# A four-layer sequence kernel: the first half's sampled attention woven in at every second slot of the second half's front, not at every fifth

### Which function is being tuned?

```python
x = x + L0_xattn(norm(x), ctx, ctx)          # 16 heads
x = x + L0_ffn(norm(x))
x = x + L1_xattn(norm(x), ctx)               # LSTM cell with attention, 64 steps in sequence
x = x + L1_ffn(norm(x))                      # norm 4, mixer of 8 experts (one picked) and a shared one
x = x + L2_xattn(norm(x), ctx, ctx)          # norm 5, mLSTM in parallel form, norm per head
x = x + L2_ffn(norm(x))                      # norm 6, quantised linear, convolution of 3 taps, linear
# L3_xattn, "sampled attention" (norm 7): each query samples 5 places of k and v per head
off = Qp @ Woff.T + boff                     # 16 heads x 5 offsets
ix = ((mod(ref + off + loc, len) / (key_len - 1) * 2) * key_len - 1) / 2
sk, sv = 0.5 * lerp(Kh, ix), 0.5 * lerp(Vh, ix)
ctx = einsum(softmax(Qh . sk / sqrt(8)), sv)
x = x + ctx @ Wo.T + bo
x = x + L3_ffn(norm(x))                      # norm 8, mixer of 8 experts, two picked
```

### What does the change do?

The slot of the sampled attention's unit s goes from 5s + 1 to 2s + 1. Its 20 units had slots 1 to 96, which is beside units 1 to 32 of the front; now they have slots 1 to 39, beside units 1 to 13, that is norm 4 (units 1 and 2) and the mixer (units 3 to 14). No instruction is added or taken away; only the order in the three engines' streams is another. The second half's sampled attention stays where it was.

```diff
         def sampled_slot(unit):
 
-            return 5 * (unit - AT["attn7"]) + 1
+            return 2 * (unit - AT["attn7"]) + 1
 
         def beside_slot(unit):
             return 3 * unit
 
 # unchanged, the caller on each engine (here TensorE):
             side_by_side((sampled_tensor(pe, 0), sampled_slot), (later_tensor(pe, 1), beside_slot))
             drain(sampled_tensor(pe, 1))
             drain(last_tensor(pe))
```

### What does the profiler show before the change?

How to read it: one execution, slowest core, us unless ns; L and a number is a source line. 1 busy time by engine, 2 the same in 40 slices (tenths; PEclk the granted TensorE clock), 3 DMA queues, 4 the chain that set the end, 5 groups by cost and what they waited for, 6 DMA issues and landing times.

```text
span 585.3 us, 17355 instructions; the slowest of 8 cores (575.0 to 585.3 us)
## 1 busy us (share of the span) xinstructions
PE 420.3 (72%) x7402; PEld 265.9 (45%) x7402; DVE 284.7 (49%) x1112; ACT 182.7 (31%) x596; POOL 35.5 (6%) x61
## 2 busy tenths in 40 slices
PE   3667876687768887678877984777698843464597
PEld 2555443353434443345543542443477722352366
DVE  1325546434455444565553545564545455334644
ACT  2044343443212222422234125323324333143011
POOL 1710006300020000000000000000000000000000
PEclk9977676667968999798995656677769555556889
DMA  8001322223320000000000000000000000000000
GB/s 239 12 2 38 79 88 62 62 63 77 108 64 2 3 2 3 3 2 3 2 2 2 1 3 2 2 1 3 1 0 3 1 1 0 1 2 1 1 1 9
DMA packets 3820, 13.92 MB, mean 24 GB/s; under 512 B 544, under 2 KB 672, under 8 KB 3488
## 3 DMA queue, kind: packets, MB, share of 16 engines
q1 hardware_dynamic: 3744, 12.82, 7.8%
HBM read 12.68 MB, written 0.13 MB: 22 GB/s over the span
## 4 chain that ended last, share of the span: by engine, by line
PE 50%; DVE 26%; ACT 16%; issue 6%; DMA 1%; DVEq 0%; SPq 0%; ACTq 0%
PE ps L625 9%; PE ps L631 4%; ACT l_p L697 4%; PE ps L643 4%; PE ps L804 4%; PE ps L663 3%; PE ps L813 3%; PE ps L791 3%; DVE l_pt L683 3%; ACT L165 3%; DVE l_nmax L680 2%; DVE ln_r L168 2%; PE ps L224 2%; DVE l_uv L674 2%; PE ps L617 2%
## 5 line engine op out<-in xcount | busy, mean ns | idle before, releaser
L625 PE MATMUL ps<-l_fill 128*128 128x384 bf16 x330 | 84.7, 394 | 1.6 <-DVE m_l L927 1.3
L625 PEld LDWEIGHTS ps<-l_fill 128*128 128x128 bf16 x330 | 30.6, 110 | 34.7 <-issue 23.9
L674 DVE SCALAR_TENSOR_TENSOR l_uv<-l_tt 128x64 f32<-128x64 f32 x64 | 16.0, 250 | 56.2 <-ACT l_tt L693 55.8
L699 ACT ACTIVATE l_attn<-l_yt 128x4 f32<-128x4 f32 x64 | 13.2, 205 | 86.2 <-DVE l_yt L689 86.2
L697 ACT ACTIVATE l_p<-ps,l_nmax 128x65 f32<-128x65 f32 x64 | 20.3, 317 | 56.9 <-DVE l_nmax L680 56.8
L643 PE MATMUL ps<-l_cq,l_hm 128*4 128x64 f32 x512 | 21.0, 239 | 23.4 <-DVE l_hm L679 23.2
L656 PE MATMUL ps<-l_sum,pack_lstm 128*4 128x1 f32 x512 | 13.7, 166 | 31.5 <-ACT l_p L697 31.3
L631 PE MATMUL ps<-pack_lstm,l_attn 128*4 128x128 f32 x504 | 31.1, 328 | 6.8 <-ACT l_attn L699 6.5
L617 PE MATMUL ps<-pack_lstm,xn 128*4 128x128 f32 x512 | 33.1, 342 | 0.0
L680 DVE TENSOR_REDUCE l_nmax<-ps 128x1 f32<-128x65 f32 x64 | 14.4, 225 | 36.5 <-PE ps L643 36.5
L168 DVE RECIPROCAL ln_r<-ln_r 128x132 f32<-128x132 f32 (+5 forms) x16 | 16.8, 1052 | 31.1 <-ACT ln_r L165 31.1
(11 more groups left out here) (311 smaller groups left out, 826.7 us busy)
## 6 DMA issues: line engine op xcount, KB each, us to landing
pack_moe<-in_moe SPq DMA_DIRECT2D x16, 433.0 KB, 3.5
pack_lstm<-in_lstm SPq DMA_DIRECT2D x1, 1586.5 KB, 13.7
pack_attn<-in_attn SPq DMA_DIRECT2D x1, 1048.5 KB, 8.6
pack_mid<-in_mid SPq DMA_DIRECT2D x2, 485.5 KB, 3.5
pack_mid<-in_mid SPq DMA_DIRECT2D x2, 485.0 KB, 3.6
pack_first<-in_first SPq DMA_DIRECT2D x1, 448.0 KB, 3.4
pack_ffn<-in_ffn SPq DMA_DIRECT2D x1, 402.5 KB, 9.7
out_x<-pack_first SPq DMA_DIRECT2D x1, 128.0 KB, 1.7
```

Source lines behind the costliest of these rows:

```text
L625: nc.tensor.matmul(ps[:, SC, 128:128 + FILL], l_fill16[:, 0:128], l_fill16[:, 0:FILL], start=True, stop=True)
```

### How long did it take before?

| | |
|---|---|
| time before, median of 3 runs | 586.66 us (585.77 to 587.26) |
| the profiled execution's own time | 586.85 us |
| its span on the slowest core (core 3) | 585.3 us |
| PE busy | 420.3 us (72%) |
| DVE busy | 284.7 us (49%) |
| ACT busy | 182.7 us (31%) |
| chain that ended last | PE 50%, DVE 26%, ACT 16%, issue 6% |

### What was expected?

The prediction took TensorE to bound the mixer and a half-clock, engine-hopping chain to bound the stages behind it. 10 us gained less 7 us given back made 3 us net: 583.3 us forecast, range 578.0 to 589.0 us.

### Faster or slower?

Run time went up by 1.4%.

| | before | after |
|---|---|---|
| median of 6 runs | 586.84 us (585.77 to 587.26) | 594.38 us (590.92 to 597.48) |
| ratio to before, 95% interval | | 1.0136 (1.0097 to 1.0175) |
| profiled execution / span of its slowest core | 586.85 / 585.3 us | 593.34 / 591.8 us (core 6) |
| spans of the eight cores | 575.0 to 585.3 us | 578.1 to 591.8 us |

The kernel became 7.5 us slower. On a second visit to the chip it measured 591.26 us (median of seven runs; an eighth, of 598.64 us, was a slow run and is left out, also from the ratio) against 586.89 us, ratio 1.0083 (1.0053 to 1.0112). So the size of the loss varies between 4.4 and 7.5 us; its sign does not.

A forecast was written before the change was run, and what follows sets the result against it.

The forecast's parts named there:

- 7 us given back in it: In the mixer: 3.5 us of TensorE work, 2.5 us of uncovered waits, 1 us of products held up by softmaxes.
- What bounds the two stretches: Second half's front: TensorE at full clock limits the mixer; norm 5 to norm 6 is an engine-hopping chain at half clock.
- Ten microseconds gained behind the mixer: Norm 5, mLSTM, head norm, norm 6: sampled pieces leave the chain; 10 us counted of about 12.0 us.
- The sum of sampled pieces in the chain, 12.0 us: Sampled attention's pieces standing in the chain between 448.5 and 487.5 us, about 12.0 us, some hiding other waits.
- Work added to TensorE, 3.5 us: In the mixer: five more spreads and six more samples, at 0.23 and 0.39 us, on a full TensorE.
- Waits added, 3.5 us: In the mixer: spreads waiting for the absolute value, 2.5 us; two more softmaxes on VectorE delaying products, 1 us.
- The clock: In the mixer: taken as full; staying at half longer appeared only in the slower case, mixer 13 us longer.
- strongest way to the slower side: Mixer: starved TensorE stays at half clock longer, units await softmax; 13 us longer, about 589.5 us; slower side's chance 0.20.
- Nothing changed behind the front: Stages after the second half's front: claimed to keep their time, leaving the net gain at 3 us.

### Why was the prediction wrong?

The forecast was 3 us faster (10 us gained behind the mixer, 7 us given back in it); the kernel became 7.5 us slower, 594.38 against 586.84 us, and 4.4 us slower on a second visit. The direction was wrong, and the time lay outside the range of 578 to 589 us. (The forecast's own sum, 3 us off the 586.66 us that it started from, gives 583.7 us and not the 583.3 us that it names; nothing hangs on it.)

**The main cause.** All of the sampled attention was put beside norm 4 and mixer, where TensorE was already full in the fast part (busy 11.26 of 11.80 us). In the packed stretch TensorE's clock rose late on half of the cores, and the kernel's time is that of the slowest core. Norm 4 and mixer grew from 31.6 to 43.4 us on the mean core (16 profiled cores of the changed kernel), while the mLSTM stage behind shrank from 31.5 to 24.2 us only: 4.5 us net loss on the mean core. The loss has two parts.

- *The clock, on half of the cores: nearly the whole loss.* On 8 of 16 profiled cores TensorE was granted 2.4 GHz only 24 or 31 us behind the start of the stretch instead of 12, which made it 43.8 or 47.3 us long, 3.5 or 7 us more than on the others. These cores needed 174.0 or 177.6 us from the end of the LSTM to the end of the kernel, against at most 169.3 us on any core before. In both profiles of the changed kernel the slowest core was one with the latest rise (591.8 us in the first, 589.7 us in the second). With two filler matmuls ahead of each group of sampling matmuls the clock rose at 11.5 to 13.8 us on all eight cores, the longest stretch was 45.5 us, and the kernel took 589.95 us. The same fillers in the order of before cost 2.9 us and left the rise of the clock where it was, at 589.53 us. So with the late rise gone the two orders are 0.4 us apart.
- *The order, on every core: 1.5 us in these two stretches, none in the whole.* Where the clock rose at 12 us, norm 4 and mixer took 40.1 to 40.4 us in the first profile: 8.7 us more than before, against 7.3 us gained. But the last mixer then ran in 46 us, as it did on three of eight cores before, and not in 48, and from the end of the LSTM to the end of the kernel these cores took 168.2 us, as the mean core did before (168.1 us). With the sampled attention run ahead of the front, the mixer took 26.2 us and the mLSTM stage 24.2 us; over that floor the sampled attention cost 12.7 us before and 14.1 us packed into the mixer. With every third slot it cost 15.0 us, and the kernel took 585.74 us, no more than before.

Step by step:

- *What bounds the two stretches*: right. The mixer is TensorE's, and the stages behind it are a chain that hops between engines at 1.2 GHz.
- *Ten microseconds gained behind the mixer*: 7.3 us came. The sum of sampled pieces in the chain, 12.0 us, was no gain in itself, as some hid the mLSTM's own work: one group of the mLSTM's matmuls (L1024) stood in the chain with 1.89 us before and stands there with 3.66 us after, and the feed-forward stage kept its 23.0 us though a piece of 0.72 us left it. The forecast took off 2 us for this; it was 4.7.
- *Work added to TensorE, 3.5 us*: too small. TensorE was busy 26.74 us in the stretch before and 31.74 us after on a core with an early rise, 5.0 us more, although its clock rose 7 us sooner. The forecast priced each spread and sample by their rows at 2.4 GHz (0.23 and 0.39 us), but the sampled units now begin in the first 12 us, at 1.2 GHz, where a spread takes 0.43 to 0.59 us and a sample 0.59 us of the chain. On the latest cores TensorE was busy 38.52 us.
- *Waits added, 3.5 us*: the total is right by luck. TensorE idled 5.2 us in the stretch before and 8.7 us after (length less busy time). But their kind was not the one forecast: two sampled units in a row cost little (0.6 to 0.9 us in two waits for the absolute value). The large waits after are 2.2 us for the weighted sum, 1.8 us for the positions (L1387) and 1.3 us for hat weights; before they were 2.5 us for the mixer's normalised input and 2.0 us for one product of the mixer.
- *The clock*: the step that failed. The sum took the clock of the mixer from the rows of before and gave its fall or rise no term. The forecast named a clock that stays low as its strongest way to the slower side, with a mixer 13 us longer and 589.5 us in all, and gave the slower side a chance of 0.20, but it told it as all or nothing. What happened is that it held on half of the cores, where the stretch grew by 12 or 16 us, and a maximum over eight cores pays for it: none of the 14 runs of the changed kernel was under 589.6 us. The Trainium skill, page "TensorE: Matmul & The Clock Gate", section "Part 1: The HAM clock gate (the "warmup" mystery)", says that the clock follows how busy TensorE has been, and that the moment of the rise differs from run to run of the same kernel. The traces agree with the second: two cores with the same 103 matmuls in the same 12.0 us parted there. By the page, a TensorE that is kept busy should soon be granted the full clock; here it was busy 16.94 of 18.80 us by the records and kept at 1.2 GHz throughout. The measurement decides: a high busy share in the profile did not bring the clock.
- *Nothing changed behind the front*: true of the mean core only (104.8 against 105.0 us). The last mixer took 46 us on every core with an early rise and 48 us on every core with a late one.

What stays open: how many cores rise late differs from run to run, and the loss with it, 7.5 us on one visit and 4.4 us on another. Moving only the last four of the 20 sampled units later gave 587.58 us on one visit and, beside the changed kernel, 588.91 against 591.26 us with overlapping intervals. On late cores it is clear, 44.9 to 45.0 us against 47.2 to 47.4 us for norm 4 and mixer. What it is in the packed stretch that holds the clock down was not isolated; that filler matmuls lift it, was shown.

### What carries over to other kernels?

Side work is best woven into stages that wait, and before it is packed beside a stage whose engine is full, the clock there has to be counted. Here every fifth slot and every third took the same time, and every second lost 4.4 to 7.5 us, almost only by the clock. Pieces of a side work that stand in a chain are worth less than their sum when they leave, since part of them hid other work; look at what would stand in the chain in their place. With a clock that changes, read it for every core and not for one, and to the end of the kernel: a stretch that rises late on half of the cores costs the whole kernel, whose time is the slowest core's. To tell such a cost from the cost of the order, add the same filler work to both orders and compare the two.

### What did the runs show of the hardware?

- The same stream of instructions saw TensorE's clock rise 12, 24 or 31 us into the same stretch. Which it was went with how the clock's earlier changes lay against the work, in 16 profiled cores of the changed kernel. Where it had fallen to 1.2 GHz within 0.3 us of the start of the stretch, it rose at 23.6 to 30.8 us (8 cores); where it had fallen 1.6 us or more ahead of it, or was high for the first 4.6 us, it rose at 11.5 to 12.0 us (8 cores).
- In the order of before the same two starts made the opposite difference: fallen within 0.3 us of the start, the clock rose at 16.8 to 17.2 us (3 cores); fallen 1.6 us or more ahead, at 18.7 to 18.9 us (5 cores).
- Two filler matmuls of 384 columns ahead of groups of sampling matmuls brought the clock of cores with the unlucky start up at 13.7 to 13.9 us (5 cores), not at 23.6 to 30.8 us. In the order of before they left its rise at 16.8 to 18.8 us.
- On late cores a wait of TensorE of 2.2 us in otherwise dense work was followed by a fall to 1.2 GHz (granted clock 0.90 from the rise to the end of the mixer), where two waits of 0.8 and 1.3 us in its place left it at 1.00. It is no rule: cores that rose at 23.6 us had no fall within the stretch behind the same 2.2 us, and three others fell behind the two short waits.
- The last mixer, with one stream of instructions and 147 matmul records on each core, took 45.9 us at a granted clock of 0.87 on one core and 48.3 us at 0.85 on another.
